# A two-layer block on 8 cores: half 1's step input formed in another order, its sum with x taken on TensorE, and EPS added on GpSimd

**Profile.** The page is one execution under the profiler, slowest core; times in us unless marked ns, Lnnn a source line. Parts: engine busy times, 40 slices in busy tenths (PEclk is TensorE's granted clock), DMA queues, the critical chain, the costliest instruction groups (busy, mean ns, idle before and its releaser), DMA issues.

```text
span 81.8 us, 1639 instructions; the slowest of 8 cores (81.3 to 81.8 us)
## 1 busy us (share of the span) xinstructions
PE 75.8 (93%) x568; PEld 70.4 (86%) x568; DVE 56.7 (69%) x190; ACT 44.7 (55%) x129; POOL 12.7 (16%) x26
## 2 busy tenths in 40 slices
PE   5998999999979999999999999999999999999900
PEld 5997979999959999988999987999997889999700
DVE  0056556458799998999999999656998725658260
ACT  4286791698657684999936006457161442533410
POOL 6730000280006400020003020200030400002000
PEclk9999999999999999999999999999999999999996
DMA  0699999999999981000000000000000000000101
GB/s 4 208 214 277 275 255 301 322 328 335 349 324 288 345 328 60 0 0 0 0 0 0 8 0 0 0 0 0 4 0 0 0 8 0 0 0 0 64 0 64
DMA packets 2473, 8.92 MB, mean 109 GB/s; under 512 B 409, under 2 KB 802, under 8 KB 1954
## 3 DMA queue, kind: packets, MB, share of 16 engines
q1 hardware_dynamic: 2322, 8.44, 33.5%
q10 hardware_dynamic: 144, 0.39, 1.3%
HBM read 8.57 MB, written 0.26 MB: 108 GB/s over the span
## 4 chain that ended last, share of the span: by engine, by line
PE 73%; DVE 9%; DMA 7%; ACT 4%; issue 2%; SPq 1%; DVEq 0%; ACTq 0%
PE bank L548 18%; PE bank L449 9%; PE bank L421 9%; PE bank L557 8%; DMA weights_sb<-in_weights 7%; PE bank L514 7%; PE bank L268 3%; PE bank L333 2%; PE bank L535 2%; PE bank L304 2%; PE bank L491 2%; PE bank L369 2%; ACT L747 2%; DVE state L1063 1%; PE bank L500 1%
## 5 line engine op out<-in xcount | busy, mean ns | idle before, releaser
L548 PE MATMUL bank<-x_turned,weights_sb 128*128 128x128 f32 x128 | 15.7, 276 | 0.0
L548 PEld LDWEIGHTS bank<-x_turned,weights_sb 128*128 128x128 f32 x128 | 15.2, 192 | 0.6 <-ACT x_turned L743 0.4
L863 ACT ACTIVATE expert_hidden<-bank,vectors_sb 128x128 f32<-128x128 f32 x42 | 12.8, 373 | 3.4 <-PE bank L421 3.3
L421 PE MATMUL bank<-gelu_h,weights_sb 128*128 128x128 f32 x84 | 12.6, 281 | 0.1
L449 PE MATMUL bank<-weights_sb,expert_hidden 128*128 128x128 f32 x80 | 12.4, 278 | 0.1
L421 PEld LDWEIGHTS bank<-gelu_h,weights_sb 128*128 128x128 f32 x84 | 10.9, 191 | 0.5 <-ACT gelu_h L851 0.2
L449 PEld LDWEIGHTS bank<-weights_sb,expert_hidden 128*128 128x128 f32 x80 | 10.7, 191 | 0.6 <-ACT expert_hidden L863 0.3
L895 ACT ACTIVATE expert_hidden<-bank 128x128 f32<-128x128 f32 x16 | 4.4, 275 | 8.5 <-PE bank L548 8.4
L1418 POOL TENSOR_TENSOR ln_rstd<-ln_rstd,neg_half 128x1 f32<-128x1 f32 x6 | 3.7, 618 | 33.5 <-DVE ln_rstd L1073 33.5
L1192 DVE SCALAR_TENSOR_TENSOR expert_hidden<-expert_hidden,bank 128x128 f32<-128x128 f32 x16 | 4.5, 284 | 5.1 <-ACT expert_hidden L895 5.0
L557 PE MATMUL bank<-weights_sb,expert_hidden 128*128 128x256 f32 x32 | 8.1, 380 | 0.0
(11 more groups left out here) (170 smaller groups left out, 123.2 us busy)
## 6 DMA issues: line engine op xcount, KB each, us to landing
weights_sb<-in_weights SPq DMA_DIRECT2D x4, 1024.0 KB, 20.2
weights_sb<-in_weights SPq DMA_DIRECT2D x2, 768.0 KB, 11.6
weights_sb<-in_weights SPq DMA_DIRECT2D x2, 512.0 KB, 9.6
gate_a_and_x<-in_head_a ACTq DMA_DIRECT2D x1, 384.0 KB, 4.1
weights_sb<-in_weights SPq DMA_DIRECT2D x1, 384.0 KB, 13.8
consts_sb<-in_consts SPq DMA_DIRECT2D x1, 264.0 KB, 6.1
weights_sb<-in_weights SPq DMA_DIRECT2D x1, 264.0 KB, 10.2
weights_sb<-in_weights SPq DMA_DIRECT2D x1, 256.0 KB, 6.1
```

Source lines behind the costliest of these rows:

```text
L421: pe.matmul(first_bank[n][:, 0:P], w[:, col:col + P], h_gelu[h][:], start=True, stop=True).then_inc(hid_z[h].sem, 1)
L548: last = pe.matmul(in_ring(h, j)[:, g * P:(g + 1) * P], w[:, col:col + P], x3_t[h][:, kt, :], start=kt == 0, stop=kt == CT - 1)
L863: act.activation(hid[h][:, t, :], first_bank[h * NT + t][:, 0:P], ACT.Gelu, bias=b).then_inc(hid_ready[h].sem, 1)
```

**Old kernel.**

| | before |
|---|---|
| median of 3 runs | 83.92 us (83.72 to 93.76) |
| the profiled execution's own time | 83.62 us |
| its span, slowest core | 81.8 us (cores: 81.3 to 81.8) |
| TensorE matmul busy | 75.8 us, 93% |
| VectorE busy | 56.7 us, 69% |
| ScalarE busy | 44.7 us, 55% |
| GpSimd busy | 12.7 us, 16% |
| TensorE's share of the chain that ended last | 73% |
| VectorE's share of that chain | 9% |

**Task.**

```python
def _layernorm(x, axis=-1, eps=1e-05):
    m = jnp.mean(x, axis=axis, keepdims=True)
    v = jnp.var(x, axis=axis, keepdims=True)
    return (x - m) / jnp.sqrt(v + eps)
...
r = jax.nn.sigmoid(jnp.einsum('bsd,hd->bsh', x, Wa) + ba)
i = jax.nn.sigmoid(jnp.einsum('bsd,hd->bsh', x, Wx) + bx)
log_a = -C * jax.nn.softplus(-Lam) * r
a = jnp.exp(log_a)
u = jnp.sqrt(1.0 - a ** 2) * (i * x)
...                                     # h = a_t * h + u_t over the positions
x = _layernorm(x + recurrence(x))       # sublayer 1, the code above
x = _layernorm(x + experts(x))          # 8 routed experts (top 2), a shared one, a core path
x = _layernorm(x + linear_attention(x)) # 16 heads, decaying sums of k and k*v
x = _layernorm(x + gated_ffn(x))        # silu(x W1) * (x W3), Hadamard, W2
```

**Change tried.** Half 1's step input is formed as (0.5 times root times x), which needs no gate, and then (tanh + 1) times that. The first of the two is placed on VectorE after the first mean. VectorE's sum of x and the state of half 1 is dropped: TensorE transposes x of half 1 into a bank early and accumulates the state onto it by a matmul with the identity. As that bank is then in use, half 0's logits go to the bank `upto`, and this bank is opened for the second sublayer's sum later, behind the state's products, where it was opened between the two gate products. EPS is added by GpSimd, ahead of its power, in the six norms that it serves.

```diff
-        logit_bank = [turn[1], turn[1]]
+        logit_bank = [upto, turn[1]]
...
-            def turn_y1():
-                pe.wait_ge(y_ready[1].sem, y_ready[1].nth())
-                pe.wait_ge(route[0].sem, route[0].nth())
+            def turn_x1():
+                pe.wait_ge(cst_loaded.sem, 16)
+                pe.wait_ge(x_1_loaded.sem, 16)
                 for c in range(CT):
-                    last = pe.transpose(turn[1][:, c * P:(c + 1) * P], y[:, c, :], ident)
+                    pe.matmul(turn[1][:, c * P:(c + 1) * P], x[1][:, c, :], ident, is_transpose=True, start=c == 0, stop=False)
+
+            def turn_state1():
+                for c in range(CT):
+                    pe.wait_ge(scanned[1].sem, scanned[1].nth(c))
+                    last = pe.matmul(turn[1][:, c * P:(c + 1) * P], state[:, c, at(1)], ident, start=False, stop=c == CT - 1)
                 last.then_inc(y_turned[1].sem, 1)
...
+                    pe.wait_ge(route[0].sem, route[0].nth())
                     pe.wait_ge(zero_ready.sem, zero_ready.nth())
                 open_sum(upto, x1_opened[h])
...
             i_products(0)
-            open_x1(0)
             i_products(1)
             output_biases()
             turn_x0(0)
+            turn_x1()
             idle(0, 4)
...
             second(0, 7)
-            turn_y1()
+            turn_state1()
+            open_x1(0)
             first(0, 10)
...
+            def scaled_x1():
+                dve.wait_ge(x_1_loaded.sem, 16)
+                dve.wait_ge(a_root[1].sem, a_root[1].nth())
+                dve.scalar_tensor_tensor(out=gated[:, :, at(1)], in0=root_a[:, :, at(1)], scalar=0.5, in1=x[1], op0=ALU.mult, op1=ALU.mult)\
+                    .then_inc(gx_ready[1].sem, 1)
...
+            def step_input1():
+                dve.wait_ge(i_tanh[1].sem, i_tanh[1].nth(CT - 1))
+                dve.wait_ge(gx_ready[1].sem, gx_ready[1].nth())
+                dve.scalar_tensor_tensor(out=step_in[:, :, at(1)], in0=th_i[:, :, at(1)], scalar=1.0, in1=gated[:, :, at(1)], op0=ALU.add, op1=ALU.mult)\
+                    .then_inc(u_ready[1].sem, 1)
...
-            def state1():
-                dve.wait_ge(scanned[1].sem, scanned[1].nth(CT - 1))
-                dve.tensor_tensor(y[:, :, :], state[:, :, at(1)], x[1], ALU.add).then_inc(y_ready[1].sem, 1)
-
             def ln_variance(i, h, src, ready):
                 dve.wait_ge(ready.sem, ready.nth())
                 then(dve.bn_stats(st[h][:, i, :], src), ln_stats[i][h])
-                then(dve.bn_aggr(mv[h][:, i, :], st[h][:, i, :]), ln_mv[i][h])
-                dve.tensor_scalar(rs[h][:, i, 0:1], mv[h][:, i, 1:2], EPS, None, ALU.add).then_inc(ln_var[i][h].sem, 1)
+                dve.bn_aggr(mv[h][:, i, :], st[h][:, i, :]).then_inc(ln_mv[i][h].sem, 1)
...
             first_mean()
+            scaled_x1()
             first_inverse()
             first_center(0)
             first_center(1)
             first_copy(0)
             first_copy(1)
-            gated_x(1)
-            step_input(1)
+            step_input1()
             routing(0, 0)
             scan(1, 0)
...
             scan(1, 1)
             routing(0, 4)
-            state1()
             routing(0, 5)
...
             def rstd(i, h):
+                pool.wait_ge(ln_mv[i][h].sem, ln_mv[i][h].nth())
+                pool.tensor_tensor(rs[h][:, i, 0:1], mv[h][:, i, 1:2], eps[:, :], ALU.add).then_inc(ln_var[i][h].sem, 1)
                 pool.wait_ge(ln_var[i][h].sem, ln_var[i][h].nth())
                 pool.tensor_tensor(rs[h][:, i, 1:2], rs[h][:, i, 0:1], neg_half[:, :], ALU.pow).then_inc(ln_rstd[i][h].sem, 1)
```

More of the change, by code:

```diff
@@ L112, in program @@
             sb(n, [P, CT, seq]) for n in ("tanh_r", "tanh_i", "decay_a", "tanh_a", "square_a", "root_a", "gated_x", "step_input", "state"))
-        y = sb("x_plus_state", [P, CT, P])
         c4 = sb("four_softplus", [P, CT])
@@ L1035, in gate_w, with gated_x0 @@
                 dve.scalar_tensor_tensor(out=sq_a[:, c, :], in0=sq_a[:, c, :], scalar=1.0, in1=th_a[:, c, :], op0=ALU.add, op1=ALU.mult).then_inc(a_w.sem, 1)
[L1037 to L1040, removed]
+            def gated_x0():
+                dve.wait_ge(i_tanh[0].sem, i_tanh[0].nth(CT - 1))
+                dve.scalar_tensor_tensor(out=gated[:, :, at(0)], in0=th_i[:, :, at(0)], scalar=1.0, in1=x[0], op0=ALU.add, op1=ALU.mult)\
+                    .then_inc(gx_ready[0].sem, 1)
+            def scaled_x1():
[3 more added lines that the diff above has]
+                    .then_inc(gx_ready[1].sem, 1)
             def decay_step(c):
@@ L1049, in copy, with step_input0 @@
                 dve.tensor_copy(pair(dst), turn[0][:, 0:D]).then_inc(done.sem, 1)
[L1051 to L1055, removed]
+            def step_input0():
+                dve.wait_ge(a_root[0].sem, a_root[0].nth())
+                dve.wait_ge(gx_ready[0].sem, gx_ready[0].nth())
+                dve.scalar_tensor_tensor(out=step_in[:, :, at(0)], in0=root_a[:, :, at(0)], scalar=0.5, in1=gated[:, :, at(0)], op0=ALU.mult, op1=ALU.mult)\
+                    .then_inc(u_ready[0].sem, 1)
+            def step_input1():
[3 more added lines that the diff above has]
+                    .then_inc(u_ready[1].sem, 1)
             def scan(h, c):
@@ L1306, in _ @@
             decay_step(1)
-            gated_x(0)
+            gated_x0()
             gate_w(0)
@@ L1310, in _ @@
             gate_w(1)
-            step_input(0)
+            step_input0()
             scan(0, 0)
@@ L1448, in clear @@
                 pool.memset(eps[:, :], EPS).then_inc(eps_ready.sem, 1)
+                pool.wait_ge(eps_ready.sem, eps_ready.nth())
                 pool.memset(ones[:], 1.0).then_inc(ones_ready.sem, 1)
```

**After the run.** Run time went down by 0.99%.

| | before | after |
|---|---|---|
| undisturbed runs | 83.92, 83.72 us | 83.11, 82.98 us |
| ratio, 95% interval | | 0.9901, [0.9878, 0.9924] |
| profiled execution | 83.62 us | 83.11 us |
| span by core | 81.3 to 81.8 us | 80.4 to 81.3 us |
| TensorE matmul busy | 75.8 us | 76.2 us |

The change makes the kernel faster by 1.0%, 0.83 us by the ratio times 83.94 us, the median of 23 runs of the kernel before beside the experiments. In this comparison two runs of each kernel were disturbed, at 93.6 to 94.8 us, so the ratio rests on the others.

What follows compares the result with a forecast made beforehand. TensorE, busy 93% of the span, was taken to bound the kernel. About 0.1 us lost by 25 us, plus norm costs, less 0.1 or 0.2 us from VectorE's room, made about nothing beside 83.92 us: 83.8 us, range 83.2 to 84.6.

Steps and rivals of the forecast that it cites:

- the two places where it stands idle: TensorE stands 0.4 us for half 1's sum of x and state, 0.10 us before the second products; both go, 0.5 us.
- the scan of half 1 would end about 0.4 us earlier: On VectorE, without the sum and with the gated product moved into its idle 0.4 us, half 1's scan ends earlier.
- the scaled x would overfill VectorE's gap by 0.1 us: On the way to the first diagonal, the scaled x exceeds VectorE's gap by about 0.1 us, a loss.
- dropping the sum on VectorE helps to end the stands: Without VectorE's sum of x and half 1's state, and with the gated product moved, both TensorE stands go: 0.5 us.
- the TensorE work costs 0.11 us ahead of the first norm and 0.37 us at the turn: Early transposes add 0.11 us net of the moved bank opening; state products and opened bank add 0.37 us at the stall.
- the GpSimd add costs up to 0.15 us at two norms: At the turns at 36.66 and 65.73 us, an EPS add of some 0.3 us costs each 0 to 0.15 us.
- The strongest way to slower: GpSimd's add takes as long as the power; three norms' turns each wait 0.4 us longer, 1.2 us, about 84.9 us.
- The prediction's sum for the part up to 25 us into the span: By 25 us: 0.5 us won less 0.11, 0.1 and 0.37 us, so about 0.1 us lost.
- the room that VectorE got: VectorE gets about 0.8 us of room before 37 us, paying some 0.1 or 0.2 us while TensorE is full.

**Why the prediction missed: the path to the first combine.**

The prediction said that the change does about nothing, 83.8 us with a range of 83.2 to 84.6 us. The kernel takes about 83.0 us, where it took 83.8 us, ratio 0.9901, [0.9878, 0.9924].

**The main cause.** Half 1's step input needed two products behind its tanh, and all of half 0's routing, up to the first combine of the expert outputs (VectorE's first weighting of one by its gate), queues behind them on VectorE. With the step order changed alone the kernel took 0.9905, [0.9884, 0.9927], of the time before, 0.80 us less, and the chain from the GELU table's first use to the turn (the two transposes) of x1 of half 1 fell from 10.85 to 9.99 us. Of this, 0.49 us are the product that is no longer behind the tanh. The other 0.36 us are an idle stretch of VectorE that went with it, and its cause wasn't found: that part of the gain is luck, as nobody had aimed at it. The other two parts nearly cancel: with the sum on TensorE alone the ratio was 1.001, [0.9995, 1.0026], with EPS on GpSimd alone 0.9985, [0.9971, 0.9998].

Point by point:

- *That TensorE bounds the kernel and that the gain lies in the two places where it stands idle, 0.42 and 0.10 us.* Right as to the place, wrong as to the size. The path they hung on became 0.86 us shorter with the step order alone, and TensorE got all of it: 0.50 us up to the turn, 0.22 us because the two transposes then took 0.22 instead of 0.44 us, and 0.14 us in the second products (0.10 and 0.91 us became 0.87 us). The stand cost more than its length, as the weight load behind it wasn't hidden: it began together with the first transpose in the kernel before (23.18 us), and 0.11 us ahead of it, under the matmul in front, with the step order changed (22.47 and 22.58 us). The Trainium skill, "TensorE: Matmul & The Clock Gate", section "Architectural detail: the array is 16× 32×32, not 1× 128×128", says that TensorE's queue can pull weight loads ahead of running matmuls; the 0.44 us behind a stand beside 0.22 us without one agree with that.
- *That the scan of half 1 would end about 0.4 us earlier.* This is the step that failed. It came 0.85 us earlier, counted from the first product behind the tanh (4.00 us before, 3.15 us after). The prediction counted the one product fewer, here 0.49 us, and overlooked an idle 0.36 us of VectorE ahead of the second scan, for which the trace shows nothing waited for. One wait more in VectorE's program, for a load that had long landed, took that stand away with all the work in place, and shortened the chain by 0.25 us.
- *That the scaled x would overfill VectorE's gap by 0.1 us.* It cost nothing: the product took 0.38 us and ended before ScalarE's root was there, and the stage from the first statistics to the table's first use took 3.10 us before and 3.09 us after. And the gap wasn't needed: with the scaled x placed later, in the wait for the tanh, the chain to the turn of x1 was 10.01 us.
- *That dropping the sum on VectorE helps to end the stands.* With the sum on TensorE alone the chain up to the turn of x1 stayed at 10.84 us. ScalarE's tanh of the gates takes as long as the sum did: VectorE's routing steps around it were 0.59 us apart with the sum in between and 0.56 us without it, 0.34 us of them idle.
- *That the TensorE work costs 0.11 us ahead of the first norm and 0.37 us at the turn.* The first was right: 0.22 us more in that stage (3.94 to 4.16 us), less the bank's 0.11 us in front. The second was too much: beside the step order alone, the sum on TensorE cost 0.15 us there. State products and opened bank took 0.34 us more than the turn, nearly as predicted, but the products behind them then took 0.67 us instead of 0.87 us. All in all the sum part loses 0.3 us: with step order and sum together the ratio was 0.9939, [0.9917, 0.9961].
- *That the GpSimd add costs up to 0.15 us at two norms.* The add took 0.19 us, within the bounds of 0.10 and 0.57 us. At the third norm of half 1 it did cost: from the turn of x3 of half 1 to the output it took 13.48 us instead of 13.41 us. But at the second norm of half 0 the sign was wrong: VectorE's add waited for VectorE's own aggregate (the operation that makes mean and variance), and held the routing behind it back. The routing went on 0.29 us behind the aggregate's start before (34.69 to 34.98 us) and 0.10 us behind it after (34.37 to 34.47 us). From aggregate to apply 1.37 us became 1.21 us, and the part brings 0.16 us on top of the other two, by stages. The prediction had seen the add only as a length that moves, and not as a wait in the middle of a queue that is full. The strongest way to slower, an add as long as the power of 0.57 us, didn't come. Its price of 1.2 us, put on 83.92 us, would have been 85.1 us and not 84.9 us.

The prediction's sum for the part up to 25 us into the span was a loss of about 0.1 us; the stages up to the turn of x1 gained 0.61 us, the bank's 0.11 us counted. Three terms make the difference of 0.7 us: the path won 0.86 us and not 0.5 us, the scaled x cost nothing and not 0.1 us, and the sum on TensorE cost 0.15 us and not 0.37 us at the turn. The later stages gained 0.17 us, within the 0.1 or 0.2 us that the prediction gave them, but by the EPS part and not by the room that VectorE got: with the step order and the sum alone the second and third norm took 21.79 us, as before.

**What to carry to other kernels.**

When an engine stands for something, follow the releaser's own queue back to where it last waited, and count every operation and every idle stretch in it: here each piece taken out of that queue, work or idle, came back in full on TensorE, and the one operation that lay within another engine's round trip brought nothing. Put the part of a product that is ready early ahead of the wait, so that only one operation is left behind the late operand. On a full queue, an operation that reads the result of the one just ahead costs a wait as well (here 0.29 us against 0.10 us until the next operation); it may be cheaper on an engine that idles, even if it takes longer there (0.19 us against 0.15 us).

**What the runs showed of the hardware that wasn't expected.**

- VectorE stood 0.34 to 0.37 us at one place of its program, ahead of half 1's second scan, in each kernel with the old step order (before, sum alone, EPS alone), on all eight cores. It didn't with one wait more some way ahead of it, nor in any kernel with the new step order. The trace has nothing that it waited for. What stands behind it wasn't found.
- GpSimd's power of one column took 0.57 us in the kernel before, and 1.43 us in the kernel after, where VectorE's butterfly of 1.23 us (a sum and difference of weights, 24.48 to 25.71 us, two inputs in SBUF) had begun 0.24 us earlier; the power ended at 26.15 us, 0.44 us after the butterfly. At 63.25 us the add took 0.54 instead of 0.19 us in the same way, and ended 0.04 us after the butterfly that had begun 0.16 us ahead of it. The Trainium skill, "SBUF — State Buffer", section "SBUF: two separate sides", says that VectorE, in an operation with two SBUF inputs, and GpSimd, in one that reads SBUF, hold their shared ports one after the other, for a whole instruction; the trace agrees with it in both places, where the butterfly was first. It doesn't where the power was first. In the kernel before, the power began 0.06 us ahead of a butterfly, and neither took longer than it does alone (start us, us, operation):

```profile
25.13 0.57 POOL L1418 TENSOR_TENSOR ln_rstd<-ln_rstd,neg_half 128x1 f32<-128x1 f32 x1 [6.79 <-DVE ln_rstd L1073]
...
25.19 1.21 DVE L1265 TENSOR_TENSOR w_sums<-weights_sb 128x1024 f32<-128x1024 f32 x1
```

  So it mattered which of the two began first: the power lost 0.86 us in the one order and the butterfly nothing in the other. In the kernel after, the late power cost VectorE a wait of 0.21 us and TensorE none.
- On one chip TensorE's granted clock, whose levels are 1.2 and 2.4 GHz, was 0.81 of the upper one on the mean between 30 and 36 us, in the kernel with the scaled x placed late; TensorE had been busy for all of 22 to 30 us before. On that chip some core's mean clock over the span was below 0.97 in 8 of 8 runs of this kernel, in 7 of 12 with one wait more in VectorE's program, and in 1 of 17 of the kernel before. On another chip the step order alone, as busy from 22 to 30 us, kept 1.00 up to 50 us on the core looked at, and 0.988 or more over the span on every core of 6 runs. What of this the chip makes and what the missing stand was not tried.
